# Two attentions of a fused block: four quarters of the array, joint inverse deviations, another order at a head and an end

### What is the reference?

```python
def _L0_xattn_ref(x_query, x_key, x_value, Wq, bq, Wk, bk, Wv, bv, Wo, bo):
    B, D, L = x_query.shape                      # 32, 64, 512
    h, Lh = 8, 64
    q, k, v = _proj(Wq, bq, x_query), _proj(Wk, bk, x_key), _proj(Wv, bv, x_value)
    ...
    scores = jnp.einsum('hbdk,hbek->hbde', qh, kh) * scale   # 64 x 64 per head and batch
    p = jax.nn.softmax(scores, axis=-1)
    xh = jnp.einsum('hbde,hbek->hbdk', p, vh)
    ...
    return _proj(Wo, bo, x)

def _L0_ffn_ref(x, W_gate, b_gate, W_e, b_e):
    logits = x @ W_gate + b_gate
    _, top_idx = jax.lax.top_k(logits, 2)
    ...
    return y.mean(axis=2)

x = x + _L0_xattn_ref(_layernorm(x), ctx_4096, ctx_4096, ...)
x = x + _L0_ffn_ref(_layernorm(x), ...)
x = x + _L1_xattn_ref(_layernorm(x), ctx_4096, ctx_4096, ...)
x = x + _L1_ffn_ref(_layernorm(x), ...)
```

### What does the change do?

In the first attention the scores and the attention product of the two batches and two 64-row halves are written to four quarters of the array in turn instead of two; the scores then lie in two memory banks, half of the heads come out with the two batches exchanged, and the projection is split into two products, the second with a weight whose two diagonal blocks are exchanged. GpSimd takes the inverse deviations of the two layer norms (tile m + 2 of the first, tile m - 1 of the second) in one step per round; it also keeps the running counts of the experts, which VectorE kept. The experts' first rows are added by a third product of TensorE in place of an addition of VectorE, and VectorE writes the places as whole numbers directly. ScalarE copies the high part of the weights last in its round. In the second attention the first and the last rounds get another order: the transpose of tile 1 and its low part ahead of the loop, and the first half's scores of the last tile in the round before. Longer removed functions are cut; they stand in the listing above.

```diff
+        pk, pq, pvy, pr = (pb(n) for n in ("pk", "pq", "pvy", "pr"))
+        pst = stack.enter_context(nc.psum_tensor("a_pst", [P, 2, 512], F32))
+        ps, pt = pst[:, 0, :], pst[:, 1, :]
...
+        def add_seen(eng, t):
+            eng.wait_ge(r_made, t + 1)
+            want(eng, seen_ready, t)
+            eng.tensor_tensor(seenb[:, :], seenb[:, :], both[:, :], ALU.add).then_inc(seen_ready, 1)
...
-            def inverse_deviation(t, m, r, step, done):
...
+            def scale_rows(m):
+                first, last = 0 if tile(m + 2) else 1, 2 if tile(m - 1) else 1
+                if tile(m + 2):
+                    pool.wait_ge(mv_ready, m + 3)
+                    want(pool, xn_ready, m + 1)
+                if tile(m - 1):
+                    pool.wait_ge(mv2_ready, m)
+                    want(pool, xn2_ready, m - 2)
+                of, at = moments[:, m % 2, first:last, :], scales[:, m % 2, first:last, :]
+                pool.tensor_scalar(of[:, :, 1:2], of[:, :, 1:2], EPS, None, ALU.add).then_inc(rs_step, 1)
+                pool.wait_ge(rs_step, 2 * m + 5)
+                pool.tensor_tensor(at[:, :, 0:1], of[:, :, 1:2], minus_half[:, first:last, :], ALU.pow).then_inc(rs_step, 1)
+                pool.wait_ge(rs_step, 2 * m + 6)
+                for kind, done in ((1, rs2_ready), (0, rs_ready)):
+                    if first <= kind < last:
+                        pool.tensor_scalar(scales[:, m % 2, kind, 1:2], moments[:, m % 2, kind, 0:1], -1.0, scales[:, m % 2, kind, 0:1],
+                                           ALU.mult, ALU.mult).then_inc(done, 1)
...
             for m in range(-2, TILES + 4):
-                if tile(m + 2):
-                    scale_x(m + 2)
+                if tile(m + 2) or tile(m - 1):
+                    scale_rows(m)
+                if tile(m - 1):
+                    if tile(m - 3):
+                        pool.wait_ge(both_ready, m - 2)
+                    low_part(m - 1)
+                if 0 <= m - 3 < TILES - SEEN_LATE:
+                    add_seen(pool, m - 3)
                 if tile(m - 4):
                     scatter(m - 4)
-                if m >= TILES - 1 and tile(m - 1):
-                    scale_x1(m - 1)
...
-                if m < TILES - 1 and tile(m - 1):
-                    scale_x1(m - 1)
...
                     norm_x1(m - 2)
                 if tile(m):
-                    high_part(m)
                     exponent(m)
                     keep_probT(m)
+                if tile(m - 2):
+                    keep_xT(m - 2)
                 if tile(m + 1):
                     keep_v(m + 1)
-                if tile(m - 2):
-                    keep_xT(m - 2)
                 if tile(m + 2):
                     norm_x(m + 2)
+                if tile(m):
+                    high_part(m)
...
                 want(pe, s_shifted, t)
+                want(pe, pt_kept, t)
                 for j in range(4):
                     for b in range(2):
                         for r in range(2):
                             rows, cols = slice(64 * r, 64 * r + 64), slice(P * j + 64 * b, P * j + 64 * b + 64)
-                            mm = pe.matmul(ps[rows, cols], qT[rows, cols], kT[rows, cols], start=True, stop=True)
+                            at = 64 * (r ^ b)
+                            mm = pe.matmul(pst[at:at + 64, b, 64 * j:64 * j + 64], qT[rows, cols], kT[rows, cols], start=True, stop=True)
...
-                for h in range(H0):
-                    for b in range(2):
-                        rows = slice(64 * b, 64 * b + 64)
-                        mm = pe.matmul(po[rows, h // 4, 65 * (h % 4):65 * (h % 4) + 65], probT[rows, 64 * h:64 * h + 64],
-                                       v[rows, t % 2, h, :], start=True, stop=True)
+                for n in range(H0 // 2):
+                    for cross in range(2):
+                        for b in range(2):
+                            h, rows, at = n + 4 * cross, slice(64 * b, 64 * b + 64), 64 * (b ^ cross)
+                            mm = pe.matmul(po[at:at + 64, cross, 65 * n:65 * n + 65], probT[rows, 64 * (h ^ b):64 * (h ^ b) + 64],
+                                           v[rows, t % 2, h, :], start=True, stop=True)
                 mm.then_inc(o_made, 1)
...
-                pe.matmul(pvy[:, :], wo[:, :], attn[:, :], start=True, stop=True).then_inc(y_made, 1)
+                pe.matmul(pvy[:, 0:256], wo[:, :], attn[:, 0:256], start=True, stop=True)
+                pe.matmul(pvy[:, 256:512], wo_cross[:, :], attn[:, 256:512], start=True, stop=True).then_inc(y_made, 1)
...
-            def make_rank(g):
...
+            def make_rank(t):
+                pe.wait_ge(both_ready, t + 1)
+                pe.matmul(pr[:, 0:8], ones[0:1, :], region_row[0:1, :], start=True, stop=False)
+                pe.matmul(pr[:, 0:8], before[:, :], both[:, :], start=False, stop=False)
+                want(pe, seen_ready, t)
+                pe.matmul(pr[:, 0:8], ones[:, :], seenb[:, :], start=False, stop=True).then_inc(r_made, 1)
...
                 if tile(m):
                     transpose_probs(m)
+                if tile(m - 2):
+                    transpose_x(m - 2)
                 if tile(m + 1):
                     make_v(m + 1)
-                if tile(m - 2):
-                    transpose_x(m - 2)
-                if group_ending(m - 3) is not None and m >= TILES:
...
-            def add_marks(g):
...
+            def add_marks(t):
+                dve.wait_ge(hot_ready, t + 1)
+                want(dve, r_made, t)
+                want(dve, seen_ready, t)
+                dve.tensor_tensor(both[:, :], hot_kept[:, t, 0, :], hot_kept[:, t, 1, :], ALU.add).then_inc(both_ready, 1)
+
+            def pick_ranks(t):
+                dve.wait_ge(r_made, t + 1)
+                dve.tensor_tensor(picked[:, :, :], pr[:, 0:8].rearrange("p (x e) -> p x e", x=1).to_broadcast([P, 2, 8]),
+                                  hot_kept[:, t, :, :], ALU.mult).then_inc(picked_ready, 1)
+
+            def sum_ranks(t):
+                dve.wait_ge(picked_ready, t + 1)
+                with nc.allow_low_precision(reason="places are whole numbers, one term of each sum is not zero"):
+                    dve.tensor_reduce(ati[:, t, :], picked[:, :, :], AX.X, ALU.add).then_inc(at_ready, 1)
...
             for m in range(-3, TILES + 3):
-                g = group_ending(m - 3)
                 if m == 1:
                     split_gate_bias()
                 if tile(m - 3):
                     sort_logits(m - 3)
                     find_experts(m - 3)
-                if g is not None:
-                    mark_experts(g)
-                    add_marks(g)
                 if tile(m):
                     max_scores(m)
                     shift_scores(m)
+                if tile(m - 3):
+                    mark_experts(m - 3)
+                    add_marks(m - 3)
                 if tile(m - 1):
                     add_residual(m - 1)
                 if tile(m + 1):
...
                     average_x1(m - 1)
                 if tile(m + 1):
                     keep_q(m + 1)
-                if g is not None:
-                    add_region(g)
-                    pick_ranks(g)
-                    sum_ranks(g)
-                    round_ranks(g)
+                if tile(m - 3):
+                    pick_ranks(m - 3)
+                if TILES - SEEN_LATE <= m - 3 < TILES:
+                    add_seen(dve, m - 3)
+                if tile(m - 3):
+                    sum_ranks(m - 3)
...
             spread_keys(0)
             scale_x2(0)
             add_rows(1)
-            gather(2)
+            gather_one(2, 0)
             scale_x2(1)
+            gather_one(2, 1)
             gather(3)
...
             norm_x(1)
             keep_kT(7)
             keep_q(0)
-            high_weights(3)
             for m in range(TILES + 2):
                 if m + 1 < TILES:
                     keep_high_x(m + 1)
-                if m < TILES:
+                if m == 0:
+                    high_weights(3)
+                if m < TILES - 1:
                     exponent(m, 0)
                 if m + 1 < TILES:
                     keep_q_rows(m + 1)
...
                     keep_high_attn(m - 1)
                 if m + 1 < TILES:
                     keep_q(m + 1)
-                if m + 2 < TILES:
+                if m and m + 2 < TILES:
                     norm_x(m + 2)
                 if m < TILES:
                     exponent(m, 1)
+                if m == 0:
+                    norm_x(m + 2)
+                if m < TILES:
                     if m == TILES - 1:
                         ffn.keep_first_high(act)
                     if m:
                         high_part(m - 1)
                     keep_probT(m, 1, 0)
                     keep_probT(m, 1, 1)
+                if m == TILES - 2:
+                    exponent(m + 1, 0)
                 if 0 <= m - 2 < TG:
```

(98 more changed lines are left out.)

95 lines of the change are left out of this document (30 added, 65 removed).

### What does the profiler show before the change?

The page is one execution under the profiler, slowest core; times in us unless marked ns, Lnnn a source line. Parts: engine busy times, 40 slices in busy tenths (PEclk is TensorE's granted clock), DMA queues, the critical chain, the costliest instruction groups (busy, mean ns, idle before and its releaser), DMA issues.

```text
span 897.0 us, 19708 instructions
## 1 busy us (share of the span) xinstructions
PE 855.2 (95%) x7537; PEld 697.0 (78%) x7537; DVE 439.6 (49%) x900; ACT 346.7 (39%) x567; POOL 291.4 (32%) x412
## 2 busy tenths in 40 slices
PE   5999999699999979999999899999999999999997
PEld 4788878588888857777777688878888788878885
DVE  4898877244444567888888732213222212122112
ACT  3655654233333356766666532321222122211110
POOL 4588876000000577777763231112020002002000
PEclk9999999799999989999999999999999999999999
DMA  8556666686553543554432431110030003001001
GB/s 290 176 199 240 224 208 226 240 282 237 166 165 127 180 147 83 161 159 134 136 80 58 135 106 48 48 33 0 13 118 12 1 12 106 1 30 65 0 1 47
DMA packets 55084, 105.24 MB, mean 117 GB/s; under 512 B 8050, under 2 KB 12146, under 8 KB 54866
## 3 DMA queue, kind: packets, MB, share of 16 engines
q1 hardware_dynamic: 48226, 84.98, 29.3%
q0 software_dynamic: 5120, 16.78, 5.8%
q10 hardware_dynamic: 1648, 2.23, 0.7%
HBM read 67.99 MB, written 35.98 MB: 116 GB/s over the span
## 4 chain that ended last, share of the span: by engine, by line
PE 75%; issue 2%; ACT 2%; DMA 1%; DVE 1%; POOL 1%; SPq 0%; DVEq 0%; ACTq 0%; POOLq 0%
PE c_ps L1237 9%; PE c_ps L1239 9%; PE c_ps L1238 9%; PE c_bank L1749 4%; PE c_bank L1275 3%; PE c_bank L1276 3%; PE c_bank L1281 3%; PE c_bank L1810 3%; PE c_bank L1750 3%; PE c_bank L1754 3%; PE c_ps L1785 2%; PE c_bank L985 2%; PE c_bank L986 2%; PE c_bank L991 2%; PE c_po L985 2%; PE c_po L986 2%
## 5 line engine op out<-in xcount | busy, mean ns | idle before, releaser
L1314 DVE SCALAR_TENSOR_TENSOR d_hid<-c_ps,d_b_up,d_silu 128x512 f32<-128x512 f32 (+1 forms) x44 | 33.0, 750 | 229.9 <-PE c_ps L1239 229.9
L1237 PE MATMUL c_ps<-d_nT_hi,gate_up_hi 128*128 128x512 f32 (+1 forms) x352 | 140.0, 398 | 0.0
L1239 PE MATMUL c_ps<-d_nT_hi,gate_up_lo 128*128 128x512 f32 (+1 forms) x352 | 138.7, 394 | 0.0
L1238 PE MATMUL c_ps<-d_nT_lo,gate_up_hi 128*128 128x512 f32 (+1 forms) x352 | 138.4, 393 | 0.0
L1193 ACT ACTIVATE d_silu<-c_ps,d_b_gate 128x512 f32<-128x512 f32 (+1 forms) x44 | 30.3, 688 | 141.6 <-PE c_ps L1239 141.6
L1153 POOL TENSOR_TENSOR late_x<-late_x,d_b_down 128x512 f32<-128x512 f32 x16 | 21.8, 1395 | 187.6 <-DMA late_x<-x_after_attention 187.6
L1239 PEld LDWEIGHTS c_ps<-d_nT_hi,gate_up_lo 128*128 128x128 f32 (+1 forms) x352 | 65.3, 185 | 16.5
L1238 PEld LDWEIGHTS c_ps<-d_nT_lo,gate_up_hi 128*128 128x128 f32 (+1 forms) x352 | 65.4, 186 | 15.8
L1237 PEld LDWEIGHTS c_ps<-d_nT_hi,gate_up_hi 128*128 128x128 f32 (+1 forms) x352 | 65.3, 186 | 15.3
L1200 ACT ACTIVATE d_hid_hi<-d_hid 128x512 fp32r<-128x512 f32 (+1 forms) x44 | 27.8, 632 | 126.0 <-DVE d_hid L1314 126.0
L1004 ACT ACTIVATE b_rowsT_hi<-c_bank 128x512 fp32r<-128x512 f32 x39 | 23.3, 599 | 85.4 <-PE c_bank L974 85.3
(11 more groups left out here) (297 smaller groups left out, 1959.3 us busy)
## 6 DMA issues: line engine op xcount, KB each, us to landing
b_rows<-expert_rows SPq DMA_DIRECT2D x39, 256.0 KB, 2.7
expert_results<-b_result SPq DMA_DIRECT2D x39, 256.0 KB, 2.5
a_wstage<-L_ffn_W_e SPq DMA_DIRECT2D x16, 512.0 KB
late_x<-x_after_attention SPq DMA_DIRECT2D x28, 256.0 KB, 4.0
c_stage<-gate_up SPq DMA_DIRECT2D x16, 344.0 KB, 3.4
out<-late_x SPq DMA_DIRECT2D x16, 256.0 KB, 2.8
x_after_attention<-late_x SPq DMA_DIRECT2D x12, 256.0 KB, 3.8
c_y_in<-x_after_attention SPq DMA_DIRECT2D x12, 256.0 KB, 2.8
```

Of the source, the lines that this page charges most:

```text
L1237: pe.matmul(bank[0:w, :], gu_hi[:, cols], nT_hi[:, g % 2, k, :], start=k == 0, stop=False)
L1238: pe.matmul(bank[0:w, :], gu_hi[:, cols], nT_lo[:, g % 2, k, :], start=False, stop=False)
L1239: mm = pe.matmul(bank[0:w, :], gu_lo[:, cols], nT_hi[:, g % 2, k, :], start=False, stop=k == KD - 1)
```

### How long did it take before?

| what | value |
|---|---|
| time, median of 3 runs | 899.86 us (899.41 to 900.63) |
| profiled execution | 898.77 us, span 897.0 us, granted clock 0.987 of full speed |
| TensorE matmul busy | 855.2 us, 95% |
| VectorE, ScalarE, GpSimd busy | 439.6, 346.7, 291.4 us |
| chain that ended last | TensorE 75%, issue 2%, ScalarE 2%, others 1% or less each |
| first attention | about the first 163 us of the span |
| second attention | about 306 to 515 us |

### Faster or slower?

Change in run time: -0.26%.

The changed kernel takes 897.35 us, the median of 17 runs (895.45 to 902.44), beside 899.86 us for the kernel before (17 runs, 898.00 to 903.49). The ratio is 0.9974 with a 95% interval of 0.9963 to 0.9985: 2.5 us less, where 18 us less had been predicted, and above the upper end of the predicted range.

The account below looks back on a forecast made before the run. The prediction took TensorE to set the pace almost alone where the change acts. It summed 12 us (first attention), 4 us (second attention's end) and 2 us (its head) to 18 us less: 882 us, range 873 to 892.

Parts of the forecast that it names:

- The mechanism: First attention: scores and attention in four quarters fall from 1.15 to about 0.74 us each; TensorE saves about 0.65 us a tile.
- the 10 us of the prediction: First attention: TensorE's saving of about 0.65 us a tile, taken over 16 tiles.
- The step that failed: First attention: 10 us over 16 tiles counted within a stage gain of 12 us, with 1 us lost in engine coupling.
- The second term: Second attention: 4 us gained at its end and 2 us at its head.
- the wait of 3.00 us for the exponent: End of the second attention: this TensorE wait should mostly vanish, with the slow stretch behind it, for 4 us.
- the wait of 3.15 us for the turned queries: Head of the second attention: this longest TensorE wait was to stay; the head was still counted as 2 us gained.
- The side that was feared: First attention: quarters do not overlap, new waits add 0.4 us a tile, costing 6 us: 906 us; chance of slower 0.04.

### Why was the prediction wrong: the pace was right, the tail was not looked at?

**The mechanism held.** The prediction said that scores and attention in four quarters would fall from 1.15 us to about 0.74 us each and that TensorE would save 0.65 us of the 7.97 us of a tile, which makes about 7.3 us. They took 0.69 and 0.70 us, and the pace was 7.28 us. From tile 3 to tile 15 the scores took 36.83 to 124.17 us where they had taken 36.02 to 132.34: 9.0 us gained over 12 tiles, 0.8 us lost at the start, and the last tile's scores 8.2 us ahead. The loss at the start is that execution's: four other traces with the same first attention have tile 3 at 34.35 to 35.14 us and the last tile's scores at 121.7 to 122.5 us, about 10 us ahead. So the 10 us of the prediction did reach the last tile. The change also gives the scores of the two batches a memory bank each, and no run separates that from the quarters. The Trainium skill, page "TensorEngine Tiling (Array Packing)", sections "The Solution" and "Theoretical Speedup", gives four independent tiles of 64 x 64 and up to 2 times for a small dimension; by that page an estimate for two quarters becoming four is 1.15 / 2 = 0.58 us. The trace shows 1.15 / 0.69 = 1.67 times, less than that bound.

**The step that failed.** The prediction multiplied the gain per tile by 16 and took the product, 10 us of the 12 us it gave the first attention, as the gain of the stage. For the way the engines wait for each other it took off 1 us. That holds only if all that meets the pipeline at its end moves forward with it; the stretch from the last tile's scores to the experts' first products grew by 10.8 us, from 34.40 to 45.23. One thing did not move forward: the key and value weights of the second attention, whose first product stands in TensorE's list between the last tile's transposes and its attention product.

**The main cause of the small gain is a wait of 6.05 us of TensorE for those weights.** They are loaded behind an expert weight load in SyncE's list, and that load waits for GpSimd to finish the low part of an earlier weight, at 125.14 us. So TensorE came 8.4 us earlier than before the change and the weights only 1.9 us earlier; the 0.6 us of slack that the kernel before had became a wait. Behind the wait TensorE ran at half clock for 8 us: four groups of products took 2.04, 1.15, 1.88 and 2.06 us instead of 1.06, 0.70, 1.06 and 1.06, which is 3.25 us more. Together 6.05 + 3.25 = 9.3 us, more than the 8.2 us gained; the count of the experts' rows, the last step of TensorE that needs all tiles, came 0.4 us later than before the change (152.63 against 152.23 us). Then GpSimd, whose new order has the inverse deviations and a low part ahead of the scatters and which had waited 9.78 us for the last tile's moments, still had four tiles to scatter, where three were left before: the last scatter came 4.1 us later than before, and the experts began 2.7 us later instead of several us earlier.

The run that shows it moved nothing but the issue of these two loads, ahead of the expert weight load. The wait vanished, the granted clock of the tail was 1.00 instead of 0.88, the experts began 10.6 us earlier, 8.5 us of it counted from the last tile's scores, and the kernel took 889.61 us, 0.9868 of the time before (0.9845 to 0.9892) instead of 0.9974. So the two loads explain 8.5 of the 10.8 us that the tail had grown by. The other 2.3 us stayed; they lie behind TensorE's last count, where GpSimd scatters, and moving a low part of GpSimd behind the scatters took 0.6 to 1.4 us off. The rival reading, that this order of loads is better in any case, is refuted: in the old kernel the same edit gave 902.63 us, 1.0032 (1.0011 to 1.0053). And with the first half of the change alone, the loads left where they were, the kernel took 900.58 us, 0.9998 (0.9981 to 1.0016), with the same wait, there 5.94 us.

**The second term was mis-sized.** The prediction gave the second attention 6 us: 4 at its end and 2 at its head. Put alone into the old kernel, that half of the change measured 0.9994 (0.9974 to 1.0014), so half a us, and at most about 2.3. At the end the wait of 3.00 us for the exponent did go, as forecast, but waits of 1.12 us for the transposed probabilities that ScalarE copies and 0.39 us for the low part of the first gate weights came, and the first gate products ran 0.63 us each instead of 0.39, at the lower clock: the slow stretch moved from the scores into the network, and from its first gate product to the end every trace with the new order is 1.5 us longer (383.3 to 383.4 us against 381.8 to 381.9). At the head the wait of 3.15 us for the turned queries went too, which the prediction had left standing. In its place VectorE stood 4.5 us for a row sum of GpSimd in the middle of its list, with the next low part behind it, and TensorE waited 1.6 to 2.8 us for that. With these statistics moved behind the scores, on top of the earlier loads, the wait was gone and the kernel took 886.74 us, 0.9835 (0.9813 to 0.9857), against 889.61 us with the earlier loads alone; the two intervals overlap a little.

**The side that was feared did not come.** The prediction's way to a slower kernel was that the quarters would not overlap and that the joint deviations would lengthen each tile. The quarters overlap (0.69 us where two took 1.15), and the pace of 7.28 us has the joint deviations in it already. What cost the time was named nowhere in the prediction.

**What stays open.** Which half of the change brought the 2.5 us that were measured is not shown: alone, the halves measured 0.9998 and 0.9994, neither to be told from 1. In the profiled execution of the changed kernel the expert stage is 3.75 us longer than before; 1.96 us of it is one wait for a bias, which some executions of other variants show too and some do not, and the rest was not traced. Moving GpSimd's last low part behind the scatters brought the experts forward a little and the time stayed at 888.82 us. How much a wait costs through the lower clock behind it differs: with the first attention's change alone, behind 5.94 us of wait, only the first two groups were slow (2.05 and 1.15 us), 1.4 us instead of 3.25.

### What carries over to other kernels?

A gain per tile times the number of tiles is the gain of a pipeline only up to the first thing in its tail that does not come from the pipeline: look in the timeline for the loads that the next stage's first products need, when they land, and how much slack the consumer has now (here 0.6 us). A load that waits for nothing itself still waits for all that stands ahead of it in its issuing engine's list, so after a change of pace the places in that list have to be read again, and an edit there can be worth 8 us after the change and cost 2 to 3 before it, as here. The same holds for an in-order compute engine: an operation that waits for a slow producer belongs behind those that others wait for.

### What did the runs show of the hardware?

- Four quarters with 32 passes of 64 columns in float32 take 0.69 us, 21.6 ns a pass, against 1.15 us, 36 ns a pass, with two. In the four-quarter order the scores also go to two memory banks in turn; no run has one without the other.
- After TensorE had stood for 6.05 us, its next products took twice their time (2.04 against 1.06 us), at a granted clock of 0.50, the lower of the two levels, until about 142 us; with the wait removed the granted clock of that tail was 1.00. A stop can cost more than its own length: here 3.25 us beside 6.05, and 1.4 beside 5.94 in the run with the first attention's change alone.
- Issuing one of these loads takes SyncE 0.4 to 1.6 us, and its place in the list cost 6 us of TensorE. The Trainium skill, page "DMA: Bandwidth & Descriptors", section "Issuing engines are not separate DMA queues", says that issuing from several engines saves only the time of the issue, which is usually small. The trace agrees that the issue is small, 0.4 to 1.6 us against 6.0 and 7.1 us to landing. It also shows that a load behind a waiting one waits with it. No run issued these loads from another engine.
